# Sums on VectorE and one full-array matmul for the attention norms' statistics, in place of 32-row matmuls over every tile

**Profiler page.** One profiled execution on the slowest core, in us unless ns is written; L12 is line 12 of the kernel. 1 busy time (PEld: TensorE's weight loads), 2 busy tenths in 40 slices (PEclk: granted clock), 3 DMA queues, 4 the chain that ended last, 5 costly groups with the idle time before them and its releaser, 6 DMA issues.

```text
span 2686.2 us, 61659 instructions; the slowest of 8 cores (2682.4 to 2686.2 us)
## 1 busy us (share of the span) xinstructions
PE 2647.7 (99%) x21644; PEld 1247.8 (46%) x21644; DVE 1920.2 (71%) x3183; ACT 1354.8 (50%) x2718; POOL 218.0 (8%) x365
## 2 busy tenths in 40 slices
PE   6999999999999999999999999999999999999998
PEld 2444444444444444444444444444444444444444
DVE  5877777777577777676777767777686777777774
ACT  4555465555454455444454544455544545555451
POOL 1000000000001111111101111111111000000000
PEclk9999999999999999999999999999999999999999
DMA  9857887774624333433333443433465555445443
GB/s 150 179 111 193 167 181 150 158 164 104 159 35 94 72 69 76 94 81 89 78 74 76 82 91 81 90 72 70 84 204 142 127 119 132 129 107 142 110 126 95
DMA packets 218443, 306.03 MB, mean 114 GB/s; under 512 B 77856, under 2 KB 127008, under 8 KB 217120
## 3 DMA queue, kind: packets, MB, share of 16 engines
q0 software_dynamic: 79632, 134.26, 26.7%
q1 hardware_dynamic: 138512, 167.81, 23.5%
HBM read 243.32 MB, written 109.05 MB: 131 GB/s over the span
## 4 chain that ended last, share of the span: by engine, by line
PE 97%; DVE 1%; issue 1%; ACT 1%; DMA 0%; DVEq 0%; POOL 0%; ACTq 0%; POOLq 0%
PE P L439 97%; DMA s_xb<-x 0%; DVE s_xk L1060 0%; DVE s_xr L1064 0%; DVE s_xb L1034 0%; ACT L834 0%; ACT s_s L834 0%; ACT s_xsq L778 0%; DVE s_kact L1070 0%; DVE s_d L1052 0%; ACT s_kr L827 0%; DVE s_U L1046 0%; DVE s_msq L1023 0%; DVE s_xa L1301 0%; ACT s_la L926 0%
## 5 line engine op out<-in xcount | busy, mean ns | idle before, releaser
L439 PE MATMUL P<-s_xk,s_W_wkf 128*128 128x512 bf16 x2048 | 454.6, 380 | 7.5 <-DVE s_xk L1060 7.3
L439 PE MATMUL P<-s_kact,s_W_wvf 128*128 128x512 bf16 x2048 | 447.4, 379 | 2.7 <-DVE s_tr L1080 2.6
L439 PE MATMUL P<-s_xr,s_W_wr 128*128 128x512 bf16 x2048 | 448.6, 379 | 0.6 <-DVE s_xr L1064 0.6
L827 ACT ACTIVATE s_kr<-P 128x512 bf16<-128x512 f32 x256 | 149.5, 596 | 388.5 <-PE P L439 342.3
L1080 DVE SCALAR_TENSOR_TENSOR s_tr<-P,s_s 128x512 bf16<-128x512 f32 x256 | 176.4, 692 | 197.5 <-PE P L439 187.1
L439 PEld LDWEIGHTS P<-s_kact,s_W_wvf 128*128 128x128 bf16 x2048 | 200.1, 98 | 244.4 <-issue 3.9
L439 PEld LDWEIGHTS P<-s_xk,s_W_wkf 128*128 128x128 bf16 x2048 | 198.5, 98 | 246.7 <-issue 10.9
L439 PEld LDWEIGHTS P<-s_xr,s_W_wr 128*128 128x128 bf16 x2048 | 200.1, 98 | 241.8 <-issue 1.8
L834 ACT ACTIVATE s_s<-P 128x512 bf16<-128x512 f32 x256 | 148.8, 597 | 196.4 <-PE P L439 196.0
L439 PE MATMUL P<-s_xn,s_W_wg 128*128 128x512 bf16 x1024 | 243.4, 380 | 1.1 <-issue 1.1
L439 PE MATMUL P<-s_xn,s_W_wk 128*128 128x512 bf16 x1024 | 241.9, 379 | 1.2 <-DVE s_xa L1301 1.2
(11 more groups left out here) (99 smaller groups left out, 3138.6 us busy)
## 6 DMA issues: line engine op xcount, KB each, us to landing
s_xres<-x SPq DMA_DIRECT2D x64, 1024.0 KB, 8.3
s_xb<-x POOLq DMA_DIRECT2D x96, 512.0 KB, 8.8
x<-s_xres SPq DMA_DIRECT2D x32, 1024.0 KB, 7.7
s_xa<-x POOLq DMA_DIRECT2D x128, 256.0 KB, 4.0
x<-s_xa POOLq DMA_DIRECT2D x128, 256.0 KB, 3.3
o<-s_xres SPq DMA_DIRECT2D x32, 1024.0 KB, 6.1
s_W_wkf<-wkf POOLq DMA_DIRECT2D x1, 2048.0 KB, 23.2
s_W_wr<-wr POOLq DMA_DIRECT2D x1, 2048.0 KB, 35.0
```

The lines of the kernel that those rows point to most:

```text
L439: return e.matmul(*args, skip_group_check=True, **kw)
L827: e.activation(kr[m % 2][:], P[n % 6][:, :], AF.Relu).then_inc(evF[n % 6], 1)
```

**Timings so far.**

| | before |
|---|---|
| time, median of 3 runs | 2689.48 us (lowest 2688.28) |
| profiled execution, its time | 2687.78 us |
| its span, slowest core | 2686.2 us |
| granted TensorE clock | 0.999 to 1.000 on all cores |
| TensorE busy | 2647.7 us (99%) |
| VectorE busy | 1920.2 us (71%) |
| ScalarE busy | 1354.8 us (50%) |
| chain that ended last | TensorE 97% of the span |
| 81.66 us of attention, about a round (1120.00 to 1201.66) | TensorE 81.63, VectorE 58.34, ScalarE 40.63 us busy |

**Task.**

```python
# x: (32, 2048, 1024)
x = x + 0.5 * ffn(layernorm(x))
x = x + attn(layernorm(x))
x = x + 0.5 * ffn(layernorm(x))

def attn(x):        # 16 heads of 64
    q, k, v = heads(x @ Wq.T), heads(x @ Wk.T), heads(x @ Wv.T)
    a = sigmoid(heads(x @ Wg.T))
    # over t:  h = a_t[..., None] * h + k_t[..., None] * v_t[..., None, :]
    #          y_t = einsum('bhd,bhde->bhe', q_t, h)
    return (layernorm(y) * gamma + beta) @ Wo.T

def ffn(x):         # x_prev: x one step earlier in time
    r = sigmoid((mu_r * x + (1 - mu_r) * x_prev) @ W_r.T)
    k = (mu_k * x + (1 - mu_k) * x_prev) @ W_k.T
    return r * (square(relu(k)) @ W_v.T)
```

**Change tried.** In attention the four column groups of ones and the two spreads go. VectorE adds the 8 tiles of x pairwise into one, in place, and likewise the tiles of their squares and those of y and its squares; ScalarE now squares y from PSUM as it copies it. One matmul with a 128x128 matrix of -1/1024 then gives the mean on all partitions ahead of the unit's Q, and one with 1/1024 gives the mean square behind the unit's block. The row operations take 128x512 elements instead of 64x256, and the logarithm's exponential writes the reciprocal deviation straight to its tile. VectorE's work in a unit is reordered around the scan. The norms outside the rounds (those of the FFN steps but the first of the last layer, and the last y) keep their form. The diff, with allocations, semaphores and constants mostly left out:

```diff
@@ -43,6 +43,11 @@
     return 19 + 2 * a
 
 
+def xsums(i):
+
+    return i - A0
+
+
 def norm_at(N):
 
     a, j = N // NJ, N % NJ
@@ -96,9 +101,16 @@
 AU_LAST = [max(n for n in AU.values() if n % 3 == b) // 3 + 1 for b in range(3)]
 
 
+def kind(L):
+
+    if L in (lx(0), lx(1), lx(F2 + 1), ly(NG - 1)):
+        return "matmul"
+    return "sums" if lx(A0) < L < lx(F2 + 1) else "rows"
+
+
 def row_ops(L):
 
-    return 8 if lx(2) <= L <= lx(A0) or L >= lx(F2 + 2) else 1
+    return 8 if kind(L) == "rows" else 1
 
 
 def rows_done(L):
@@ -108,7 +120,12 @@
 
 def by_matmul(L):
 
-    return sum(row_ops(n) == 1 for n in range(L + 1))
+    return sum(kind(n) == "matmul" for n in range(L + 1))
+
+
+def by_sums(L):
+
+    return sum(kind(n) == "sums" for n in range(L + 1))
 
 
...
+    yq = at("yq", 4 * TW, BF16, o + 48 * KB)
+    ya = at("ya", 2 * TW, BF16, o + 52 * KB)
...
+    msqs = at("msqs", TW, F32, o + 4 * KB)
+    xs = at("xs", 2 * TW, BF16, o + 6 * KB)
...
+    allneg = at("allneg", 128, BF16, o + 2880)
+    allpos = at("allpos", 128, BF16, o + 3136)
...
@@ -466,7 +492,28 @@
                 stats(lx(i), xb, xsq, s_xb, 16 * (i + 1), a_xsq, NJ * i)
 
             def ystats(a):
-                stats(ly(a), yraw[a % 2], ysq, None, 0, v_ysq, NJ * a)
+                stats(ly(a), yraw[a % 2], ysq, None, 0, v_ysq, 0)
+
+            def mean_of_sums(of, i):
+
+                L = (ly if of == "y" else lx)(i)
+                e.wait_ge(a_rs, rows_done(L - 1))
+                if of == "y":
+                    e.wait_ge(v_ya, 5 * (i + 1))
+                else:
+                    e.wait_ge(v_xs, 4 * xsums(i))
+                mm(PL[:, :], allneg[:], (ya if of == "y" else xs)[:, 0:TW], start=True, stop=True).then_inc(t_stat, 1)
+
+            def mean_of_squares(of, i):
+
+                L = (ly if of == "y" else lx)(i)
+                e.wait_ge(a_nm, rows_done(L))
+                e.wait_ge(a_sq, L + 1)
+                if of == "y":
+                    e.wait_ge(v_yq, 5 * (i + 1))
+                else:
+                    e.wait_ge(v_xq, 3 * xsums(i))
+                mm(PL[:, :], allpos[:], (yq if of == "y" else xsq)[:, 0:TW], start=True, stop=True).then_inc(t_sq, 1)
 
             def bcast_mean(L):
                 e.wait_ge(a_ems, by_matmul(L))
@@ -722,18 +769,15 @@
             for N in range(NN):
                 ln = norm_at(N)
                 if ln:
-                    (ystats if ln[0] == "y" else xstats)(ln[1])
-                    L = (ly if ln[0] == "y" else lx)(ln[1])
+                    mean_of_sums(*ln)
                 proj("Q", N, "wq", t_q)
                 proj("K", N, "wk", t_kk)
-                if ln:
-                    bcast_mean(L)
                 if N >= 1:
                     block_of(N)
+                if ln:
+                    mean_of_squares(*ln)
                 if N + 1 < NN:
                     proj("G", N + 1, "wg", t_g)
-                if ln:
-                    bcast_rstd(L)
                 for kind, z in extras(N):
                     if kind == "V":
                         v_tile(z)
@@ -773,7 +817,9 @@
             def squares(i, j):
                 if j % 4 == 0:
                     e.wait_ge(s_xb[j // 4], 16 * (i + 1))
-                if j == 0 and i > 0:
+                if j == 0 and i > 0 and kind(lx(i - 1)) == "sums":
+                    e.wait_ge(t_sq, by_sums(lx(i - 1)))
+                elif j == 0 and i > 0:
                     e.wait_ge(t_stat, lx(i - 1) + 1)
                 e.activation(xsq[:, tile(j)], xb[:, tile(j)], AF.Square).then_inc(a_xsq, 1)
 
@@ -818,6 +864,22 @@
             def ln_spread_rstd(h):
                 for q in range(4):
                     e.activation(quad(rs, q, h), msq[32 * h:32 * h + 32, :], AF.Exp, scale=-0.5).then_inc(a_rs, 1)
+
+            def sums_mean(L, s_before, before):
+
+                e.wait_ge(s_before, before)
+                e.wait_ge(t_stat, L + 1)
+                e.copy(nm[:], PL[:, :]).then_inc(a_nm, 1)
+
+            def sums_square(L):
+                e.activation(msqs[:], PL[:, :], AF.Square).then_inc(a_sq, 1)
+
+            def sums_rstd(L, s_before, before):
+                e.wait_ge(v_var, L + 1)
+                e.activation(msqs[:], msqs[:], AF.Ln, bias=epsb128[:]).then_inc(a_ln, 1)
+                e.wait_ge(a_ln, L + 1)
+                e.wait_ge(s_before, before)
+                e.activation(rs[:], msqs[:], AF.Exp, scale=-0.5).then_inc(a_rs, 1)
 
             def relu(i, m):
                 F, n = fidx(i), FU[i, "K", m]
@@ -939,8 +1001,14 @@
                 e.wait_ge(t_y, N + 1)
                 if a >= 2 and j == 0:
                     e.wait_ge(t_o, NJ * (a - 1))
-                e.copy(bct(yraw[a % 2][:, tile(j)]),
-                       PYv[:, :, 0:256].rearrange("p c (b t) -> p b c t", b=4)).then_inc(a_y, 1)
+                y = PYv[:, :, 0:256].rearrange("p c (b t) -> p b c t", b=4)
+                if a < NG - 1:
+                    if j >= 4:
+                        e.wait_ge(v_yq, 5 * a + 1 + (j >= 6))
+                    elif j == 0 and a > 0:
+                        e.wait_ge(t_sq, by_sums(ly(a - 1)))
+                    e.activation(bct(yq[:, tile(j if j < 4 else 2 + j % 2)]), y, AF.Square)
+                e.copy(bct(yraw[a % 2][:, tile(j)]), y).then_inc(a_y, 1)
 
...
@@ -962,30 +1030,34 @@
             for N in range(NN):
                 a, j = N // NJ, N % NJ
                 ln = norm_at(N)
+                if ln:
+                    L = (ly if ln[0] == "y" else lx)(ln[1])
+                    if ln[0] == "y":
+                        sums_mean(L, v_cen, 4 * (A0 + a + 2))
+                    elif a >= 2:
+                        sums_mean(L, v_yc, 4 * (a - 1))
+                    else:
+                        sums_mean(L, v_cen, 4 * (A0 + a + 1))
                 decays(N)
+                if ln:
+                    sums_square(L)
                 if N >= 1 and extras(N - 1) and extras(N - 1)[1][0] == "V":
                     v_evac(extras(N - 1)[1][1])
-                if ln:
-                    L = (ly if ln[0] == "y" else lx)(ln[1])
-                    ln_mean(L)
-                    ln_rstd(L)
                 if N >= 3:
                     y_evac(N - 3)
-                if ln and ln[0] == "y":
-                    ln_nm(L, v_app, 4 * (A0 + a + 2))
-                elif ln:
-                    if a >= 2:
-                        e.wait_ge(v_yn, 4 * (a - 1))
-                    ln_nm(L, v_app, 4 * (A0 + a + 1))
                 if N + 1 < NN:
                     g_evac(N + 1)
-                if ln:
-                    ln_rs(L)
+                if ln and ln[0] == "y":
+                    sums_rstd(L, v_app, 4 * (A0 + a + 2))
+                elif ln and a >= 2:
+                    sums_rstd(L, v_yn, 4 * (a - 1))
+                elif ln:
+                    sums_rstd(L, v_app, 4 * (A0 + a + 1))
                 if extras(N) and extras(N)[0][0] == "V":
                     v_evac(extras(N)[0][1])
-                if j >= 4:
-                    squares(A0 + a + 2, 2 * j - 8)
-                    squares(A0 + a + 2, 2 * j - 7)
+                if 4 <= j < 7:
+                    for m in range(3 * (j - 4), min(3 * (j - 4) + 3, NJ)):
+                        squares(A0 + a + 2, m)
...
@@ -1022,6 +1094,35 @@
                 e.wait_ge(a_sq, L + 1)
                 e.tensor_tensor(msq[:, :], PL[64:128, 0:HW], msq[:, :], ALU.subtract).then_inc(v_var, 1)
 
+            def var_of_sums(L):
+                e.wait_ge(t_sq, by_sums(L))
+                e.wait_ge(a_sq, L + 1)
+                e.tensor_tensor(msqs[:], PL[:, :], msqs[:], ALU.subtract).then_inc(v_var, 1)
+
+            def x_sum(i, n):
+
+                done = 4 * (xsums(i) - 1)
+                if n == 0:
+                    e.wait_ge(t_stat, lx(i - 1) + 1)
+                    e.wait_ge(s_xb[0], 16 * (i + 1))
+                    e.tensor_tensor(xs[:], xb[:, 0:1024], xb[:, 1024:2048], ALU.add).then_inc(v_xs, 1)
+                elif n < 3:
+                    e.wait_ge(s_xb[1], 16 * (i + 1))
+                    e.wait_ge(v_xs, done + n)
+                    e.tensor_tensor(xs[:], xs[:], xb[:, 1024 * n + 1024:1024 * n + 2048], ALU.add).then_inc(v_xs, 1)
+                else:
+                    e.wait_ge(v_xs, done + 3)
+                    e.tensor_tensor(xs[:, 0:512], xs[:, 0:512], xs[:, 512:1024], ALU.add).then_inc(v_xs, 1)
+
+            def x_square_sum(i, n):
+
+                if n == 0:
+                    e.wait_ge(a_xsq, NJ * (i + 1))
+                else:
+                    e.wait_ge(v_xq, 3 * (xsums(i) - 1) + n)
+                h = 2048 >> n
+                e.tensor_tensor(xsq[:, 0:h], xsq[:, 0:h], xsq[:, h:2 * h], ALU.add).then_inc(v_xq, 1)
+
...
@@ -1116,10 +1217,19 @@
                 gates(i)
 
             def gates(i):
+
+                sums = i == A0 - 1
+                if sums:
+                    x_sum(i + 2, 0)
                 for p in range(4):
```

(114 more changed lines are left out.)

**Outcome.** New time over old: 0.9885, so faster.

| | before | after |
|---|---|---|
| time, median | 2688.88 us | 2657.92 us |
| ratio, 95% interval | | 0.9885 [0.9872, 0.9899] |
| span of the slowest core | 2686.2 us | 2656.5 us |
| VectorE busy | 1920.2 us (71%) | 2013.2 us (76%) |
| ScalarE busy | 1354.8 us (50%) | 1401.4 us (53%) |

Each median is of four runs, one of them slow (one die at a lower granted clock); the fast three alone give 2688.28 and 2657.72 us.

The account below looks back on a forecast made before the run. The prediction took TensorE to bound attention, busy 99% of the span. From the time before, 2688.88 us, it took 34.7 us of statistics matmuls and allowed 2 to 3 us for stalls: 2657 us, range 2646 to 2676 us.

Parts of the forecast that it names:

- The rival: In attention, from the put-back run's expectation: VectorE's new order makes the gain, so most stays, under 2670 us; no chance given.
- The size: TensorE's statistics blocks in attention fall away: 16 norms of x at 1.24 us, 15 of y at 0.99, 34.7 us.
- VectorE's bill: VectorE's added sums and wider variance, squares of y leaving: about 7 us more per 81 us round, 71% to 80% busy.
- the scan late by under 1 us: VectorE in attention: centring and sums split around the scan should delay it by under 1 us.
- The step that missed: In attention, the squares' matmul waits for ScalarE's read of the mean: 2 to 3 us of stalls in all.
- the way to a slower kernel: VectorE's in-order queue delays scan and Q's, K's banks: 0.8 us in 128 units, 100 us, 2755 us; slower chance 0.05.
- the estimate for the place ahead of K: Expectation for the squares' matmul between Q and K: about 0.9 us at each of 31 norms, 28 us, 2685 us.

**Why the prediction was right, and where one step missed.**

The forecast was 2657 us within 2646 to 2676; the median is 2657.92.

- **The cause.** The change is faster because TensorE, which is busy all through attention, no longer streams 32 statistics matmuls for each of 31 norms: a full round of 8 units takes 77.07 us from Q to Q where it took 79.37. With these matmuls put back and all else left as changed, the time returned to 2688.64 us, the old one; with seven eighths of them taken out of the old kernel, and nothing else, it fell to 2662.32 us. The rival, that the new order of VectorE's work makes the gain, falls with the first of these runs.
- **The size.** The forecast took off 1.24 us for a norm of x and 0.99 for one of y, 2.23 us a round and 34.7 us in all, and let the two new matmuls stand in for the two spreads. A full round lost 2.3 us. The forecast had measured the old block from its own start; it left out the step into it, 0.31 us from the start of the last V matmul where the step to the mean's matmul is 0.21 to 0.22 us. By the full rounds about 36 us fell away (15 rounds at 2.3 us and the first norm at 1.1), a little more than the sum.
- **What was left to save on TensorE.** On TensorE the four column groups had run at once: the profile before starts four matmuls of 256 columns every 0.11 us, the time of one matmul of 256 columns in a spread (two in 0.22 us). The Trainium skill's "TensorEngine Tiling (Array Packing)", section Theoretical Speedup, gives up to 4x for a stationary side of 32 columns; the trace agrees. So where the steps are 0.11 us, fewer columns were what was left to save: eight rounds of 256 columns became one matmul of 512, 0.21 to 0.22 us from start to start. The Trainium skill's "TensorE: Matmul & The Clock Gate" has 215.7 ns for that in its section "Wait — 56ns, not 53.3ns?", and the trace agrees.
- **VectorE's bill.** Forecast: about 7 us more a round, 71% to 80%, mostly in idle time. Measured: 5.88 us more, 80%; idle time ahead of the scan fell from 12.0 to 2.4 us in 16 units. That this costs a full round nothing is shown by the run with the sums cut to 8 columns: 6.2 us less on VectorE, and the round stays at 77.05 us, while the kernel's time, 2654.15 us, falls by 3.8. The forecast also had the scan late by under 1 us, with banks read some 2 us before their next use. From the third round on the scaling of Q ended at least 2.0 us before the next V or output matmul in the kernel before, and at least 1.1 us before it after the change, so the delay was about as forecast and the margin held. A sum of two 128x1024 tiles was priced at 0.68 us, by the centring, and took that; the 2048-wide sum of squares took 1.22:

```profile
L1124 DVE TENSOR_TENSOR s_xsq<-s_xsq 128x2048 bf16<-128x2048 bf16 x2 | 2.4, 1216 | 0.0
```

  The Trainium skill's "VectorE: DVE Perf Modes", in its tier table, has 1224 ns for a bf16 tensor_tensor of 2048; this row agrees.
- **The step that missed.** The forecast allowed 2 to 3 us of stalls where the squares' matmul waits for ScalarE's read of the mean. That wait came once in the waits of the profile, 1.3 us, at the first norm; in a full round the unit is 9.77 us long, and 9.72 to 9.73 with the matmul moved ahead of the block (2656.81 us), so there it costs 0.05 us at most. The larger losses lay elsewhere. At the end of the first round, units without output tiles are 6.06 us long, and VectorE's queue delays the scan and the scaled Q by 2.4 us in two units (6.97 and 11.22 us long, against 6.06 and 9.73 with the sums cut to 8 columns): the mechanism that was named as the way to a slower kernel, in the one place where units are too short for it. The forecast had reckoned with units of 10 us throughout. In the last round one unit is 10.68 us long instead of 9.50, and 10.67 with the sums cut, so it is not the sums. The change moved the differences that the next FFN step needs (`s_d`) behind the scan; they stand in VectorE's queue ahead of the evacuation of the output tiles (`s_xa`), and TensorE's K waits for that (read from the trace; no run put this order back alone):

```profile
1923.53 2.50 DVE L1153 TENSOR_TENSOR s_d<-s_U 128x1024 bf16<-128x1024 bf16 x4
1925.95 1.41 DVE L1454 SCALAR_TENSOR_TENSOR s_xa<-P,s_wob,s_xa 128x512 f32<-128x512 f32 x2
...
1926.84 1.89 PE L465 MATMUL P<-s_xn,s_W_wk 128*128 128x512 bf16 x8 [1.01 <-DVE s_xa L1454]
```

  Between them these two places make 3.6 us.
- **Why the total fits, in part by luck.** In the mean of the eight cores attention, from the first Q to the last, is 32.4 us shorter (1241.4 to 1209.0): about 36 less the 3.6 lost. The forecast's 34.7 less 2 to 3 is the same within 1 us, with each term about 1 us too small. Behind the last Q the kernel is 1.7 us longer (719.3 to 721.0), which was not reckoned with; ahead of the first Q it is unchanged (724.0 and 724.1). Together that is the 30.6 us by which the spans differ in the mean.
- **What stays open.** Why the stretch behind attention is 1.7 us longer, though the same matmuls run there, no run shows. On the slowest core the parts are 33.7 us of attention and 29.7 us of span, but 1.3 us of the 33.7 is one long unit of the kernel before (11.24 us where the same unit is 9.96 in other rounds).

**What to carry over.**

When one engine has no gaps, price a change by what it takes out of that engine's stream, start to start, from the last instruction ahead of it to the first behind it, and then ask of the engine that takes the work over only whether its queue still meets each hand-over. Look for the shortest unit first, because the idle time that pays for the work is that unit's, not the average's. A matmul that needs a bank read by another engine can go anywhere behind that read: ahead of K, too early by 1 us, it cost 37.7 us here; ahead of the block or behind it made no difference that could be measured.

**What was not expected of the hardware.**

A wait is longer than the reading it waits for: ScalarE's read ended at 1219.49 us (1218.91 + 0.58) and the matmul that it released started at 1219.84, 0.35 us later, and that hand-over was what the estimate for the place ahead of K left out. And in the old kernel the statistics of x took 1.15 to 1.33 us and those of y 0.99, though they are the same 32 matmuls. The trace shows where. The block is eight steps of four matmuls, and y's steps start 0.11 us apart; so do the first six of x, but its last two come late, here 0.14 and 0.32 us after the one before:

```profile
1191.01 0.28 PE L439 MATMUL P<-s_xb,s_onesneg 128*32 128x256 bf16 x2
...
1191.16 0.29 PE L439 MATMUL P<-s_xb,s_onesneg 128*32 128x256 bf16 x2
...
1191.48 0.28 PE L439 MATMUL P<-s_xb,s_onesneg 128*32 128x256 bf16 x2
```

In the program x's block has two semaphore waits ahead of each step, for the loaded tile and for its squares, where y's has one. The squares were done by 1180.17 us, and with them the loads that they read, so nothing was still awaited. In the run that put the matmuls back, all waits stand ahead of the block, and x's took 0.99 us too. That points at the waits between the steps, but no run moved them alone. If it is so, moving x's waits would have saved some 4 us of the old kernel (an estimate: 16 norms at 1.24 less 0.99 us) without any work on VectorE.
